# Attention outputs computed transposed, with probabilities scaled before their transpose

**Profiler page.** How to read it: one execution, slowest core, us unless ns; L and a number is a source line. 1 busy time by engine, 2 the same in 40 slices (tenths; PEclk the granted TensorE clock), 3 DMA queues, 4 the chain that set the end, 5 groups by cost and what they waited for, 6 DMA issues and landing times.

```text
span 1365.0 us, 31346 instructions
## 1 busy us (share of the span) xinstructions
PE 1291.4 (95%) x7602; PEld 1039.2 (76%) x7602; DVE 782.3 (57%) x1537; ACT 632.1 (46%) x1723; POOL 666.2 (49%) x718
## 2 busy tenths in 40 slices
PE   3879999998999999998999999998999999999898
PEld 2668888887887788887887878887788888888655
DVE  7656555556665555556666555656665555655422
ACT  4434554444464444444554444445555444454311
POOL 3454455555444545654445455554545655544500
PEclk9889999999999999999999999999999999999999
DMA  7865666686666666676766665566766655555511
GB/s 235 263 186 152 176 170 169 170 230 167 198 198 160 170 167 175 168 210 178 198 200 169 169 180 154 162 193 199 215 191 181 178 157 161 165 161 144 167 39 62
DMA packets 361775, 238.42 MB, mean 175 GB/s; under 512 B 309794, under 2 KB 314530, under 8 KB 356291
## 3 DMA queue, kind: packets, MB, share of 16 engines
q1 hardware_dynamic: 258336, 149.86, 37.9%
q0 software_dynamic: 24832, 67.27, 17.4%
q10 hardware_dynamic: 78530, 20.62, 6.6%
HBM read 220.79 MB, written 14.68 MB: 173 GB/s over the span
## 4 chain that ended last, share of the span: by engine, by line
PE 80%; DVE 5%; issue 5%; ACT 4%; ACTq 3%; DMA 1%; POOL 1%; DVEq 0%; SPq 0%; POOLq 0%
PE psum L1056 17%; PE psum L1071 15%; PE psum L1041 10%; PE psum L1006 6%; PE psum L1007 6%; PE psum L1008 6%; PE psum L1112 4%; PE psum L1113 4%; PE psum L1114 4%; PE psum L1073 2%; ACT probs_sb L546 2%; PE psum L1157 2%; ACTq L539 2%; PE psum L1124 2%; PE psum L1016 1%
## 5 line engine op out<-in xcount | busy, mean ns | idle before, releaser
L411 POOL DMA_INDIRECT vv_sb<-v,rows_now_sb x512 | 545.6, 1066 | 228.3 <-issue 123.7
L831 DVE CUSTOM_DVE_ANT_0 sc_sb<-psum,mask_sb 128x544 f32<-128x544 f32 x256 | 184.9, 722 | 319.0 <-PE psum L1073 298.0
L558 ACT COPY pT_sb<-psum 128x640 f32<-128x640 f32 x256 | 176.6, 690 | 300.0 <-PE psum L1041 161.9
L1056 PE MATMUL psum<-vv_sb,pT_sb 128*128 128x128 f32 x2048 | 278.2, 279 | 4.5 <-DVE o_nat_sb L923 4.5
L1071 PE MATMUL psum<-kT_sb,qT_sb 128*128 128x512 f32 x512 | 266.5, 603 | 15.7 <-DVE bias_sb L831 11.5
L1056 PEld LDWEIGHTS psum<-vv_sb,pT_sb 128*128 128x128 f32 x2048 | 250.9, 193 | 9.3 <-DVE o_nat_sb L923 8.0
L546 ACT ACTIVATE probs_sb<-sc_sb,bias_sb 128x544 f32<-128x544 f32 x256 | 192.8, 753 | 107.8 <-DVE bias_sb L831 107.8
L1041 PE MATMUL psum<-ident_sb,probs_sb 128*128 128x128 f32 x1280 | 192.6, 282 | 16.9 <-ACT probs_sb L546 16.9
L1073 PEld LDWEIGHTS psum<-kT_new_sb,qT_sb 128*128 128x128 f32 x512 | 98.4, 192 | 124.5 <-issue 124.5
L393 POOL TENSOR_SCALAR varr_sb<-ssq_sb 128x10 f32<-128x10 f32 x32 | 7.0, 218 | 366.2 <-ACT qrope_sb L500 366.0
L1006 PE MATMUL psum<-w_hi_sb,x_hi_sb 128*128 128x512 f32 x384 | 160.0, 417 | 14.5 <-DVE w_lo_sb L670 14.5
(11 more groups left out here) (128 smaller groups left out, 1728.1 us busy)
## 6 DMA issues: line engine op xcount, KB each, us to landing
kT_sb<-kT SPq DMA_DIRECT2D x1552, 32.0 KB
wq_in_sb<-wq SPq DMA_DIRECT2D x32, 1024.0 KB, 6.8
kT_sb<-kT ACTq DMA_DIRECT2D x496, 32.0 KB
x_in_sb<-xT SPq DMA_DIRECT2D x32, 256.0 KB
vv_sb<-v,rows_now_sb POOLq DMA_INDIRECT x512
acc_sb<-stream SPq DMA_DIRECT2D x32, 256.0 KB
stage_sb<-wo SPq DMA_DIRECT2D x8, 1024.0 KB, 6.7
stream<-acc_sb SPq DMA_DIRECT2D x32, 256.0 KB, 3.3
```

The lines of the kernel that those rows point to most:

```text
L411: po.indirect_dma_start(out=vv[:, b, c, :], out_offset=None, in_=t["v"], in_offset=bass.IndirectOffsetOnAxis(ap=rows_now[:, b, c:c + 1], a ...
L558: nc.scalar.copy(pT[:, j % 2, :], psum[:, 512 * PT:512 * PT + PCOLS]).then_inc(s["pt_sb"], 1)
L831: nc.vector.tensor_tensor_reduce(out=sc[:, i % 2, :], in0=psum[:, 512 * SC:512 * SC + KEYS], in1=mask[:, i // GH % 2, :], scale=-SCALE, sc ...
L1056: ins = mm(bank(O)[:, D * (j % HALF):D * (j % HALF + 1)], pT[:, j % 2, P * c:P * (c + 1)], vals, start=(c == 0), stop=(c == CH))
```

**Starting point.**

| | before |
|---|---|
| measured, median of 3 | 1368.56 us (1365.86 to 1371.45) |
| profiled execution: own time, span | 1366.81 us, 1365.0 us |
| PE busy | 1291.4 us (95%) |
| DVE busy | 782.3 us (57%) |
| ACT busy | 632.1 us (46%) |
| POOL busy | 666.2 us (49%) |
| granted TensorE clock, 100 to 1300 us | 1.00 |
| chain that ended last | PE 80%, DVE 5%, issue 5%, ACT 4% |

**Task.**

```python
q = _rope(_rmsnorm(einsum('bsd,ed->bse', x, Wq), q_norm_w), pos)   # heads of D = 128
k = _rope(_rmsnorm(einsum('bsd,ed->bse', x, Wk), k_norm_w), pos)
v = einsum('bsd,ed->bse', x, Wv)
k_all = concatenate([k_cache[block_table], k], axis=1)             # 512 + 32 keys
v_all = concatenate([v_cache[block_table], v], axis=1)
scores = where(valid, einsum('bqhd,bkhd->bhqk', q, repeat(k_all)) * SCALE, -1e30)
probs = softmax(scores, axis=-1)
o = einsum('bhqk,bkhd->bqhd', probs, repeat(v_all))
x = x + einsum('bse,de->bsd', o.reshape(...), Wo)
```

**Change tried.**

1. The row sums are inverted, and the probabilities multiplied by the inverses, by DVE for each pair (`divide`), before TensorE turns them. The division of the outputs and `o_nat` go.
2. The value products have their operands exchanged: the values are the stationary operand, the turned probabilities the moving one. The outputs so come out with the head dimension on the partitions; the 4 transposes of `outputs` after each 4 pairs go, and ACT and DVE split them straight from the bank that the value products write (`take_outputs`, `low_outputs`). That bank is free for the next 4 pairs only after both.
3. TensorE's order in turn `i` becomes scores of pair `i`, values of pair `i-2`, transposes of pair `i-1`. The engines' other work is placed around it.
4. The normalisation of the next queries is done in two parts, in turns 6 and 7.
5. The new values are copied by four ACT copies to the partitions of their sequence, with zeros elsewhere, in the place of four DMAs to partitions 0 to 31. The fifth block of the transposes starts at an earlier column to match.

```diff
@@ -54,11 +54,11 @@
 WO_PARTS = 2
 HALVES = 2
-W_AT = ({1: (0, 1), 3: (2,), 7: (3,)}, {1: (4, 5)})
+SEAM = PAIRS + 2
+W_AT = ({1: (0, 1), 3: (2,), SEAM: (3,)}, {1: (4, 5)})
 KEYS_AT = {0: range(0, 6), 1: range(6, 11), 2: range(11, 16)}
-SEAM = PAIRS + 2
 WO_AT = {2: (0, 1), SEAM: (2, 3)}
-FIRST_WO_AT = {5: (0, 1), SEAM: (2, 3)}
+FIRST_WO_AT = {7: (0, 1), SEAM: (2, 3)}
 WAVES = TILES // WAVE
 TAIL_STEPS = 1 + BT + 2 + KC
 ROUNDER = 1.5 * 2.0 ** 23
...
@@ -527,13 +518,13 @@
                     pages[:, bass.ds((ki * BT + BT - 1) * NPP, NPP)], engines=[mybir.EngineType.Activation], min_val=0, max_val=PAGES - 1,
                     skip_runtime_bounds_check_because="the table holds pages of the cache")[1]
-            def load_values(m):
+            def keep_values(m):
                 act.wait_ge(s["v_sb"], m + 1)
                 act.wait_ge(s["pv_done"], m * PAIRS)
-                act.sem_inc(s["act_waits"], 1)
                 for b in range(BT):
-                    act.dma_start(v_new[0:S, b, :], v_nat[S * b:S * (b + 1), :]).then_inc(s["vnew_in"], 16)
+                    ins = nc.scalar.copy(v_new[S * b:S * (b + 1), b, :], v_nat[S * b:S * (b + 1), :])
+                ins.then_inc(s["v_now_done"], 1)
             def load_keys(kg, j, page):
                 act.dma_start(kT[:, BT - 1, j, :], t["kT"][bass.ds(kg * PAGES + page, 1)].rearrange("a p n -> (a p) n")
@@ -548,6 +539,11 @@
             def round_(n, kg=None, ki=None, first=False, last=False, ahead=True, new=None, weights={}, output_weights={}):
                 for i in range(PAIRS + 2):
+                    if 2 <= i < PAIRS:
+                        exponentials(n, i)
+                    if i == PAIRS and not last:
+                        take_queries(n + 1)
+                        take_new_keys(n + 1)
                     if 1 <= i <= PAIRS:
                         j = i - 1
@@ -556,7 +552,7 @@
                         if first and i == 2:
                             act.wait_ge(s["ropes_made"], 3)
                         nc.scalar.copy(pT[:, j % 2, :], psum[:, 512 * PT:512 * PT + PCOLS]).then_inc(s["pt_sb"], 1)
-                    if 1 <= i < PAIRS:
+                    if i == 1:
                         exponentials(n, i)
                     if i == 0 and kg is not None:
                         pgs = pages_of(n, ki)
@@ -577,28 +573,31 @@
                         take_kv(n + 1)
                     if i in (2, 3, 4) and not last:
                         squares(n + 1, i - 2)
-                    if i == 6:
+                    if i == HALF + 1:
                         take_outputs(n, 0)
-                    if i == 7 and ahead:
+                    if i == PAIRS and ahead:
                         split_tokens(n + 2)
                 if not last:
-                    take_queries(n + 1)
-                    take_new_keys(n + 1)
                     exponentials(n + 1, 0)
+                for piece in weights.get(SEAM, ()):
+                    act.wait_ge(s[f"w_part{piece // HALVES}"], 16 * new)
+                    split_weights(piece)
                 for piece in output_weights.get(SEAM, ()):
                     act.wait_ge(s["wo_parts"], new * (16 * WO_PARTS) + 16 * (piece // HALVES + 1))
                     split_output_weights(piece)
+                take_outputs(n, 1)
                 if not last:
-                    load_values(n + 1)
-                take_outputs(n, 1)
+                    keep_values(n + 1)
             def take_outputs(n, half):
-                act.wait_ge(s["ot_psum"], 2 * n + (half + 1))
+                act.wait_ge(s["pv_done"], n * PAIRS + HALF * (half + 1))
                 nb = BT // 2
                 nc.scalar.copy(oT_hi[:, :, nb * half:nb * (half + 1), :].rearrange("p h b s -> p b h s"),
-                               bank(MB).rearrange("p (b h s) -> p b h s", b=nb, h=QH)).then_inc(s["ot_hi"], 1)
-
+                               bank(O).rearrange("p (b h s) -> p b h s", b=nb, h=QH)).then_inc(s["ot_hi"], 1)
+
+            act.wait_ge(s["zeroed"], 2)
+            keep_values(0)
             exponentials(0, 0)
             round_(0, new=0, output_weights=FIRST_WO_AT, first=True)
             with act.Fori(0, GROUPS - 1) as g:
...
@@ -782,11 +781,13 @@
                 lo, hi = HEADS[piece].start, HEADS[piece].stop
                 nc.vector.tensor_tensor(rotated[:, lo:hi, :], rotated[:, lo:hi, :], qraw[:, lo:hi, :], ALU.add).then_inc(s["rope_add"], 1)
-            def normalise(m):
-                v.wait_ge(s["rstd_done"], m + 1)
-                v.wait_ge(s["rope_add"], 3 * (m + 1))
-                v.wait_ge(s["kn_psum"], m)
-                nc.vector.tensor_tensor(qrope[:], rotated[:], rstd[:].unsqueeze(2).to_broadcast([P, NORMED, D]),
+            def normalise(m, part):
+                if part == 0:
+                    v.wait_ge(s["rstd_done"], m + 1)
+                    v.wait_ge(s["rope_add"], 3 * (m + 1))
+                    v.wait_ge(s["kn_psum"], m)
+                hs = (slice(0, REP), slice(REP, NORMED))[part]
+                nc.vector.tensor_tensor(qrope[:, hs, :], rotated[:, hs, :], rstd[:, hs].unsqueeze(2).to_broadcast([P, hs.stop - hs.start, D]),
                                         ALU.mult).then_inc(s["ab_done"], 1)
             def take_queries(n):
...
@@ -835,6 +837,12 @@
             def round_(n, last=False, first=False, ahead=True, new=None, weights={}, output_weights={}):
                 for i in range(PAIRS + 2):
+                    if i == HALF + 2:
+                        low_outputs(n, 0)
+                    if 1 <= i <= PAIRS:
+                        divide(n, i - 1)
+                    if i == PAIRS and not last:
+                        take_queries(n + 1)
                     if 1 <= i < PAIRS:
                         masked(n, i)
                     if i >= 2 and i % GH == 0:
@@ -855,19 +863,10 @@
                         later_factors(1)
                     if first and i == 2:
                         delta_scales()
-                    if i == (PAIRS if first else 1):
-
-                        if not first:
-                            v.wait_ge(s["dw_done"], n)
-                        v.wait_ge(s["wq_loaded"], 16 * (n + 1))
-                        wflat = wT[:].rearrange("p k n -> p (k n)")
-                        nc.vector.scalar_tensor_tensor(wflat, wq_in[:], dscale[:, bass.ds(n, 1)], wflat, ALU.mult, ALU.add).then_inc(s["dw_done"], 1)
-
-                    if i == 7:
-                        low_outputs(n, 0)
-                    for piece in weights.get(i, ()):
-                        v.wait_ge(s["w_hi_done"], new * (3 * HALVES) + (piece + 1))
-                        split_weights(piece)
+                    if i == 1 and not first:
+                        v.wait_ge(s["dw_done"], n)
+                        take_delta(n)
+
                     for piece in output_weights.get(i, ()):
                         v.wait_ge(s["wo_hi_done"], new * (WO_PARTS * HALVES) + (piece + 1))
                         split_output_weights(piece)
@@ -878,6 +877,9 @@
                         cross(n + 1, 1, rope)
                         multiply(n + 1, 0, rope)
                         add(n + 1, 0)
+                    for piece in weights.get(i, ()):
+                        v.wait_ge(s["w_hi_done"], new * (3 * HALVES) + (piece + 1))
+                        split_weights(piece)
                     if i == 4 and not last:
                         multiply(n + 1, 1, rope)
                         add(n + 1, 1)
@@ -885,24 +887,30 @@
                         cross(n + 1, 2, rope)
                         multiply(n + 1, 2, rope)
                         add(n + 1, 2)
-                    if i == 5:
-                        outputs(n, 0)
-                    if i == 6 and not last:
-                        normalise(n + 1)
-                    if i == PAIRS and ahead:
-                        split_tokens(n + 2)
+                    if i in (6, 7) and not last:
+                        normalise(n + 1, i - 6)
                     if i == 4 and last:
                         prepare_mixes()
                     if i == 5 and last:
                         prepare_bias()
                 if not last:
-                    take_queries(n + 1)
                     masked(n + 1, 0)
-                outputs(n, 1)
                 for piece in output_weights.get(SEAM, ()):
                     v.wait_ge(s["wo_hi_done"], new * (WO_PARTS * HALVES) + (piece + 1))
                     split_output_weights(piece)
                 low_outputs(n, 1)
+                if ahead:
+                    split_tokens(n + 2)
+                for piece in weights.get(SEAM, ()):
+                    v.wait_ge(s["w_hi_done"], new * (3 * HALVES) + (piece + 1))
+                    split_weights(piece)
+                if first:
+                    take_delta(n)
+
+            def take_delta(n):
+                v.wait_ge(s["wq_loaded"], 16 * (n + 1))
```

(111 more changed lines are left out.)

**After the run.** Run time went up by 7.7%.

The changed kernel takes 1472.6 us (median of 4 runs, 1470.19 to 1475.98) against 1367.21 us before (4 runs, 1362.26 to 1371.45): slower by a factor of 1.077 (95% interval 1.073 to 1.082), 105 us. The profiled execution spans 1468.8 us against 1365.0.

What follows compares the result with a forecast made beforehand. TensorE, busy 95% of the span, was taken to bound the kernel; new waits of 93 to 109 us against some 60 us saved gave 32 to 48 us slower, low end taken: 1400 us, 8 times in 10 between 1356 and 1438.

Steps and rivals of the forecast that it cites:

- the sum: Whole kernel: new waits of 93 to 109 us against some 60 us saved, about 32 to 48 us slower, low end taken.
- The saving: TensorE's stream: output transposes' weight loads 31.3 us, last transposes' wait up to 23.2, idle time 6.1; some 60 us at best.
- The wait of a round's last transposes for their exponential: End of a round on TensorE: up to 23.2 us in all, should mostly go, as values and query transposes stand before them.
- The shared output bank: Mid-round: fifth pair's values wait until the output bank has been read twice, 1.4 us more on top of the copy's wait.
- The wait for the turned probabilities: Before a pair's values: the copy has less cover; 0.3 to 0.7 us on some three pairs, 1 to 1.5 us a round.
- DVE's added work: A scaling of about 0.5 us and a reciprocal per pair delay masking and exponentials by roughly 0.5 us a round.

**Why the prediction was wrong.**

The prediction was 1400 us, with a range of 1356 to 1438 us; the changed kernel took 1472.6. The direction was right and the size less than a third of what was measured, 32 us against 105.

**The main cause was not in the sum.** A round works on four sequences of tokens, and its tokens are split ahead of time into a rounded part, by ScalarE (ACT), and a remainder, by VectorE (DVE). The change moves the remainder to the end of DVE's round, behind the remainder of the last outputs, and moves the rounding on ACT behind the last copy of probabilities. The next round's first projection needs both. The prediction put this wait at nothing, by not naming it. In the changed kernel the projection waits 86.8 us in 30 rounds for the tokens' remainder, where it waited for nothing of the kind before. With the tokens' split put back alone, on both engines, the kernel took 1390.7 us, 82 us less. With DVE's remainder made late in the kernel before, and nothing else, that kernel took 1414.9 us, 47 us more. With the scaling of the probabilities left out instead, 149 us of DVE work, the kernel still took 1452.5 us and waited 86.9 us for the tokens. So the order of DVE's instructions is the main cause, not its load. The prediction followed what the new order does to scores, transposes, copies and output bank, and never asked of each moved instruction who waits for it. The diff showed it: a split that used to be made before the last outputs came behind them.

**A second cost followed from the first.** The mean granted clock fell from 0.989 to 0.972 of full speed, which by the span is 41 - 15 = 26 us, an estimate. After an idle stretch of 2.4 us ahead of a projection, matmuls started 0.43 us apart for 3 us, then 0.23 apart, that is at 1.2 and then at 2.4 GHz. With the split put back the clock was 0.984, and TensorE's busy time 20 us shorter. The waits of at most 1.8 us in the kernel before with a late remainder left the mean clock at 0.990. The Trainium skill, in TensorE: Matmul & The Clock Gate, section "Loop structure matters more than you think", ties whether matmuls stay at full clock to the loop around them; the traces here agree, as only the place of the tokens' rounding and remainder in the order differs between clocks of 0.972 and 0.984.

**Without the missing term the sum came near, but not by its own terms.** The kernel with the split put back is 22 us slower than the one before, where the sum said 32. TensorE was idle 40 us longer in it (114 us against 74) and busy 17 us less (1274.6 against 1291.4), 23 us together in the profiled executions. The paragraphs below take the terms one by one; some errors cancelled, and that is luck.

**The saving was partly misread.** The four transposes of the outputs took 0.44 us of TensorE's stream, 64 times, 28 us; the prediction said 31.3, the sum of their weight loads. The wait of a round's last transposes for their exponential, 0.46 us in nearly every round of the kernel before, is gone, as forecast. But for the idle time saved the prediction took that of the weight loads, 23.2 and 6.1 us; ahead of the matmuls themselves it was 16.9 and 1.9 us, so that some 47 us stood to be saved, not 60. The scores' waits for DVE, 11.5 us in five places, went too, which the sum did not have. In their place, at much the same points, the transposes wait for the scaled probabilities: above all in the rounds around the split of the next weights, where DVE has the scaling of each pair beside that split. This was 12.6 us in the changed kernel and 36.9 us, in waits of up to 3.8 us, once the token split is put back. There the kernel with the split put back loses its 22 us: a round without weights to split takes 38.35 us in it, from one output projection to the next, against 38.51 before.

**The shared output bank was sized right, 1.2 us a round against the 1.4 forecast, 37.1 us in all.** But it was not a price by itself. With the token split put back and a second bank given, the wait went and the kernel took 1408.8 us, 18 us more. DVE makes the outputs' remainder ahead of the next pair's scaling, so TensorE met that delay a turn later: 5.54 us instead of 5.61 over the same two turns, and 38.59 us instead of 38.35 over the round. The loss includes a wait which the second bank brought, 18.5 us for the addition of the projected outputs; the rest of it is not traced.

**The wait for the turned probabilities was overrated.** With values ahead of transposes, the prediction put 1 to 1.5 us a round on the copy of a pair's turned probabilities out of PSUM. All waits that end with this copy sum to 2.9 us in the whole kernel. ACT does run its next exponential ahead of the copy, but there is room for both: in a middle round of the kernel with the split put back the transposes start at 836.79, the exponential ends at 837.80, and the copy at 838.37, by when the scores between had taken until about 838.4. A small cost stood outside the sum: the ten value products of a pair, with their operands exchanged, take 1.22 us of the stream instead of 1.12, so a pair without a projection beside it takes 2.76 us instead of 2.70. If every one of the 256 pairs pays this, it is 15 us, an estimate.

**DVE's added work had the right size in the wrong place.** The prediction gave it 0.5 us a round, 16 us. Leaving out all scaling gained 20 us of 1472.6, by one run. But a round without weights to split took 40.95 us without the scaling and 41.03 with it, so the work costs almost nothing there; it acts in the first and last rounds and around the splits of weights.

**What to carry to other kernels.**

When a change shifts an instruction in an engine's fixed order, list who waits for its result and what stands ahead of it now; a subtraction of 0.7 us cost 2.9 us a round here, because it stood behind one that waited for the slowest chain of the round. Put what the next stage starts with ahead of what only ends the last one. Before a wait is priced as removable, follow what its releaser does next: if the same engine's delay reaches the path a turn later, removing the wait moves it.

**What the runs showed of the hardware.**

The same 128x512 matmuls of a projection started 0.43 us apart where the granted clock was 0.50 and 0.23 apart where it was 1.00. In the changed kernel TensorE waited 30 times before a projection. Behind 14 of these waits some or all of the projection's matmuls started 0.43 us apart: behind all 7 of the waits of 3.4 to 5.3 us, and behind 7 of the 23 of 2.4 us. In 8 of the 14 this began with the projection's first matmuls, in 6 only some matmuls later, with no wait between. In the kernel before with a late remainder it happened behind one of 30 waits of 1.5 to 1.8 us. So waits of one length differ: behind the wait of 2.42 us that ended at 729.63 us the starts were 0.23 apart at once, behind the one of 2.44 us that ended at 175.75 us they were not. What decides between the two stays open.
